# Attention in a three-phase transformer kernel: v is projected inside the next batch's first two head pairs, and the work around it is moved by one pair

### What does this kernel compute?

```python
def attention(q, k, v, mask):
    scores = jnp.einsum('bhqd,bhkd->bhqk', q, k) / jnp.sqrt(jnp.float32(HD))
    scores = scores * mask - 10000.0 * (1.0 - mask)
    probs = jax.nn.softmax(scores, axis=-1)
    return jnp.einsum('bhqk,bhkd->bhqd', probs, v)
ln_out = layernorm(hidden_states, ln1_s, ln1_b)
q, k, v = jnp.split(ln_out @ w_qkv + b_qkv, 3, axis=-1)
ctx = merge_heads(attention(split_heads(q), split_heads(k), split_heads(v), ltor_mask))
x = hidden_states + ctx @ w_ao + b_ao
ln_out = layernorm(x, ln2_s, ln2_b)
q = ln_out @ w_q + b_q
k, v = jnp.split(encoder_states @ w_kv + b_kv, 2, axis=-1)
ctx = merge_heads(attention(split_heads(q), split_heads(k), split_heads(v), cross_mask))
x = x + ctx @ w_co + b_co
```

### Which lines change?

Work moves in all five engines at once, and nothing is added or left out of the computation:

- The v projection of batch g is done in two halves behind the scores of pairs 0 and 1 of batch g itself, not in one piece at the end of step g-1; VectorE's bias additions follow each mask.
- x is turned at pair 2 and the context at pair 3. ScalarE scales y ahead of pair 2's exponentials, VectorE splits y behind pair 3's mask (before, pair 2's) and the context at pair 4.
- The q/k chunks are at pairs 4, 5, 6 and 7; those of 4, 5 and 7 stand right behind the scores. The output projection is split over pairs 5 and 6. The residual addition is at pair 6, the statistics at pair 7 and the normalisation at pair 0 of the next step.
- The placing of q's and k's rows waits per chunk, not per two chunks; the store of x comes between q's and k's rows of the second half, and the residual load behind them.
- GpSimd rounds the context after `cx`. In the step that changes over the weights, the third piece is rounded and split later.

```diff
@@ -72,7 +72,8 @@
     GROUPS = NH // HPG
     STACK_DMAS = 2 * 3 * HPG
     HALF_DMAS = 3 * HPG
-    QK_SLOTS = (3, 4, 6, 7)
+    QK_SLOTS = (4, 5, 6, 7)
+    EARLY = (4, 5, 7)
     CHUNKS = [(0, (0, 1)), (1, (0, 1)), (0, (2, 3)), (1, (2, 3))]
     NS = 4
 
@@ -210,14 +211,13 @@
             sp.dma_start(mask_raw[:, :, :], src.rearrange("(j p) k -> p j k", p=P)
                          ).then_inc(mask_loaded, DMA)
 
-        def stack(half, g):
-            n_qk_lo_made = counted_to(sp, NQK * g + 4 * half + 4)
+        def stack(half, kind, g):
+            n_qk_lo_made = counted_to(sp, NQK * g + 4 * half + 2 * kind + 2)
             n_scored = counted_to(sp, PAIRS * (g - 1) + 4 * half + 4)
             sp.wait_ge(ident_made, 1)
             sp.wait_ge(qk_lo_made, n_qk_lo_made)
             sp.wait_ge(scored, n_scored)
-            for kind in range(2):
-                stack_half(sp, half, kind, stacked[half])
+            stack_half(sp, half, kind, stacked[half])
 
         load_x(0, 0)
         sp.dma_start(lns[0][:, :], ln_s[0]).then_inc(ln_loaded, DMA)
@@ -253,13 +253,17 @@
                     sp.wait_ge(y_lo_made, g + 2)
                 load_x(g + 2, kinds[2])
             if not last:
-                stack(0, g + 1)
+                stack(0, 0, g + 1)
+                stack(0, 1, g + 1)
+                stack(1, 0, g + 1)
             if not first:
                 store(g - 1, (int(g > B) if isinstance(g, int) else kinds[0]))
+            if not last:
+                stack(1, 1, g + 1)
+            if not first:
                 sp.wait_ge(stored, DMA * g)
                 load_res(g, kinds[0])
             if not last:
-                stack(1, g + 1)
                 if more and kinds[2]:
                     sp.wait_ge(mask_made, g + 3 - B)
                     load_mask(masks[1][g + 2 - B])
@@ -372,10 +376,10 @@
         def step(g, cross_next=False, first=False, last=False, more=True):
             if not last:
                 round_y(g + 1)
-                if cross_next:
-                    round_c(g + 1)
             if not first:
                 round_cx(g - 1, isinstance(g, int) and g == 1)
+            if cross_next and not last:
+                round_c(g + 1)
             if isinstance(g, int) and g == B:
                 load_w(3)
                 pool.wait_ge(rows_loaded[1], 2 * DMA)
@@ -485,26 +489,26 @@
         def step(g, a, next_a, first=False, last=False, reload=False):
 
             for u in range(PAIRS):
-                if u == 7 and not last:
-                    round_qk(g + 1, 3, next_a)
+                if u in EARLY and not last:
+                    round_qk(g + 1, u - QK_SLOTS[0], next_a)
                 if u >= 2:
                     copy_probs(g, u - 2, first)
                 elif not first:
                     copy_probs(g - 1, PAIRS - 2 + u)
+                if u == 2 and not last:
+                    scale_y(g + 1, next_a)
                 exps(g, u, first)
                 if u in (0, 2) and not first:
                     copy_recip(g - 1, GROUPS - 2 + u // 2)
                 if u in (4, 6):
                     copy_recip(g, (u - 4) // 2)
-                if u == 1 and not last:
-                    scale_y(g + 1, next_a)
-                if u == 2 and next_a and not last:
+                if u == 3 and next_a and not last:
                     copy_c(g + 1)
-                if reload and u < 3:
-                    round_w(1, u)
-                if u in QK_SLOTS[:3] and not last:
-                    round_qk(g + 1, QK_SLOTS.index(u), next_a)
-                if last and u == 1:
+                if reload and u in (0, 1, 4):
+                    round_w(1, min(u, 2))
+                if u == 6 and not last:
+                    round_qk(g + 1, u - QK_SLOTS[0], next_a)
+                if last and u == 2:
                     mlp.scale_y(act, 0)
                 if last and u >= 4:
                     mlp.round_w(act, u - 4)
@@ -571,13 +575,12 @@
                     in1=qk_hi[:, n, :].bitcast(F32), op0=ALU.add, op1=ALU.subtract
                 ).then_inc(qk_lo_made, 1)
 
-        def bias_v_rows(g, par, first=False):
-            if not first:
+        def bias_v_rows(g, par, j, first=False):
+            if j == 0 and not first:
                 dve.wait_ge(pv_summed, GROUPS * (g - 1))
-            for j in range(NT):
-                dve.wait_ge(v_summed, NT * g + j + 1)
-                nc.vector.tensor_tensor(v[:, par, j, :], ps_p[:, j, :], bv_row[:, :], ALU.add
-                                        ).then_inc(v_made, 1)
+            dve.wait_ge(v_summed, NT * g + j + 1)
+            nc.vector.tensor_tensor(v[:, par, j, :], ps_p[:, j, :], bv_row[:, :], ALU.add
+                                    ).then_inc(v_made, 1)
 
         def make_mask(n, scored_before):
 
@@ -658,19 +661,20 @@
         norm_stats(1)
         normalise(1)
         dve.wait_ge(rows_loaded[0], 2 * DMA)
-        bias_v_rows(0, 0, True)
         make_mask(0, None)
         split_w(0, 3)
 
         def step(g, par, a, next_a, first=False, last=False, more=True, second=False, reload=False):
             for u in range(PAIRS):
-                if u == 0 and not first:
-                    if isinstance(g, int) and g == B:
+                mask_scores(g, u, first, a)
+                if u < NT:
+                    if u == 0 and isinstance(g, int) and g == B:
                         dve.wait_ge(rows_loaded[1], 2 * DMA)
-                    bias_v_rows(g, par, second)
-                mask_scores(g, u, first, a)
-                if u == QK_SLOTS[3] and not last:
-                    split_qk(g + 1, 3, next_a)
+                    bias_v_rows(g, par, u, first or second)
+                if u == 3 and not last:
+                    split_y(g + 1)
+                if u in EARLY and not last:
+                    split_qk(g + 1, u - QK_SLOTS[0], next_a)
                 if u == 1 and not first:
                     recips(g - 1, GROUPS - 1)
                 if u in (3, 5, 7):
@@ -679,29 +683,27 @@
                     scale_cx(g - 1, GROUPS - 2 + u // 2, False)
                 if u in (5, 7):
                     scale_cx(g, (u - 5) // 2, first)
-                if u == 2 and not last:
-                    split_y(g + 1)
-                if reload and u in (1, 2, 3):
-                    split_w(1, u - 1)
-                if u == 3 and next_a and not last:
-                    split_c(g + 1)
+                if u == 0 and not first and not last:
+                    normalise(g + 1)
+                if reload and u in (1, 2, 5):
+                    split_w(1, min(u - 1, 2))
                 if u == 4 and not first:
                     split_cx(g - 1)
-                if u in QK_SLOTS[:3] and not last:
-                    split_qk(g + 1, QK_SLOTS.index(u), next_a)
-                if more and u == 5:
+                if u == 4 and next_a and not last:
+                    split_c(g + 1)
+                if u == 6 and not first:
+                    add_res(g - 1)
+                if u == 6 and not last:
+                    split_qk(g + 1, u - QK_SLOTS[0], next_a)
+                if more and u == 7:
                     norm_stats(g + 2)
-                if u == 5 and not first:
-                    add_res(g - 1)
-                if more and u == 6:
-                    normalise(g + 2)
                 if last and u == 3:
                     mlp.split_y(dve, 0, 0)
                 if last and u >= 4:
                     mlp.split_w(dve, u - 4)
-                if isinstance(g, int) and g == G - 2 and u == 5:
+                if isinstance(g, int) and g == G - 2 and u == 6:
                     mlp.norm_stats(dve, 0)
-                if isinstance(g, int) and g == G - 2 and u == 6:
+                if isinstance(g, int) and g == G - 2 and u == 7:
                     mlp.normalise(dve, 0)
             if next_a and not last:
                 make_mask(g + 2 - B, g + 1)
...
+        def project_v(g, a, j):
...
+        def project_o(g, a, j, left=None):
...
@@ -852,48 +853,49 @@
         turn_x(0, True)
         for c in range(4):
             project_qk(0, c, 0)
-        project_v(0, 0)
-
-        def step(g, par, next_a, o_a, first=False, last=False):
+
+        def step(g, par, a, next_a, o_a, first=False, last=False):
 
             for u in range(PAIRS):
                 scores(g, u, first)
-                if u == 7 and not last:
-                    project_qk(g + 1, 3, next_a)
+                if u in EARLY and not last:
+                    project_qk(g + 1, u - QK_SLOTS[0], next_a)
+                if u < NT:
+                    project_v(g, a, u)
+                if u == 6 and not first:
+                    project_o(g - 1, o_a, 1, None if last else NQK * g + NQK + 3)
                 if u >= 2:
                     turn_probs(g, u - 2, first)
                 elif not first:
                     turn_probs(g - 1, PAIRS - 2 + u)
-                if u == 1 and not last:
```

(56 more changed lines are left out.)

### What did one profiled run look like?

The page is one execution under the profiler, slowest core; times in us unless marked ns, Lnnn a source line. Parts: engine busy times, 40 slices in busy tenths (PEclk is TensorE's granted clock), DMA queues, the critical chain, the costliest instruction groups (busy, mean ns, idle before and its releaser), DMA issues. The chain is left out here.

```text
span 1835.1 us, 32773 instructions
## 1 busy us (share of the span) xinstructions
PE 1610.8 (88%) x11072; PEld 1115.6 (61%) x11072; DVE 1164.6 (63%) x2301; ACT 966.7 (53%) x2062; POOL 321.7 (18%) x337
## 2 busy tenths in 40 slices
PE   4899999977888999879999999957999899999993
PEld 4787777766777777758888888832333333333320
DVE  5777777786888888764222222337787778868752
ACT  3666666665666666662111111203576566666674
POOL 4011111111111111112222222210112312212212
PEclk9899999989999999979999999977999999999997
DMA  7344444454544444442111012263565556546411
GB/s 208 68 99 103 105 103 104 113 149 109 143 120 121 121 118 112 95 170 86 35 35 35 34 34 67 75 138 72 120 169 136 138 148 152 135 133 167 115 57 60
DMA packets 139696, 197.29 MB, mean 108 GB/s; under 512 B 20432, under 2 KB 72280, under 8 KB 139576
## 3 DMA queue, kind: packets, MB, share of 16 engines
q1 hardware_dynamic: 134136, 180.79, 38.2%
q0 software_dynamic: 3104, 10.49, 1.9%
q10 hardware_dynamic: 2336, 4.46, 0.8%
HBM read 93.75 MB, written 42.73 MB: 74 GB/s over the span
## 5 line engine op out<-in xcount | busy, mean ns | idle before, releaser
L2167 DVE TENSOR_REDUCE style_mx<-style_ps_a 128x2 f32<-128x1024 f32 x256 | 308.7, 1221 | 55.3 <-PE style_ps_a L2396 53.3
L2009 ACT ACTIVATE style_probs<-style_ps_s 128x1024 f32<-128x1024 f32 x256 | 261.4, 1021 | 137.9 <-PE style_ps_s L2420 123.1
L454 ACT ACTIVATE attn_sc<-attn_sc,attn_neg_max 128x256 f32<-128x256 f32 x512 | 254.3, 503 | 82.1 <-DVE attn_neg_max L612 80.8
L1179 DVE TENSOR_TENSOR mlp_g_lo<-mlp_g,mlp_g_hi 128x512 fp32r<-128x512 f32 x64 | 53.9, 842 | 262.4 <-POOL mlp_g_hi L1067 262.4
L612 DVE CUSTOM_DVE_ANT_0 attn_sc<-attn_sc,attn_mask_add 128x256 f32<-128x256 f32 x512 | 207.0, 459 | 18.4 <-DVE attn_sc L601 0.2
L464 ACT ACTIVATE attn_probs_t<-attn_ps_t 128x1024 f32<-128x1024 f32 x128 | 130.9, 1023 | 144.7 <-PE attn_ps_t L825 144.5
L1128 ACT ACTIVATE mlp_g<-mlp_ps_h,mlp_b_col 128x256 f32<-128x256 f32 x128 | 53.7, 471 | 290.1 <-PE mlp_ps_h L1245 290.1
L2420 PEld LDWEIGHTS style_ps_s<-style_q_stack,style_k_stack 51*128 51x128 f32 x512 | 48.7, 186 | 240.1 <-ACT style_probs L2009 202.7
L825 PE MATMUL attn_ps_t<-attn_ident,attn_sc 128*128 128x128 f32 x1024 | 141.8, 284 | 28.2 <-ACT attn_probs_t L464 28.2
L2420 PE MATMUL style_ps_s<-style_q_stack,style_k_stack 51*128 51x512 f32 x512 | 130.7, 506 | 39.4 <-ACT style_probs L2009 24.9
L601 DVE TENSOR_TENSOR attn_sc<-attn_ps_s,attn_mask_mul 128x1024 f32<-128x1024 f32 x128 | 155.5, 1215 | 0.1
(11 more groups left out here) (212 smaller groups left out, 3461.6 us busy)
## 6 DMA issues: line engine op xcount, KB each, us to landing
attn_q_stack<-attn_qk_hi SPq DMA_DIRECT2D x256, 64.0 KB, 2.1
attn_k_stack<-attn_qk_hi SPq DMA_DIRECT2D x240, 64.0 KB, 2.0
style_qk_rows<-style_qk_hi SPq DMA_DIRECT2D x28, 512.0 KB, 2.8
style_q_stack<-style_qk_rows SPq DMA_DIRECT2D x32, 384.0 KB, 6.7
style_k_stack<-style_qk_rows SPq DMA_DIRECT2D x32, 384.0 KB, 9.3
attn_q_stack<-attn_qk_lo SPq DMA_DIRECT2D x128, 64.0 KB, 2.0
x<-attn_x_res SPq DMA_DIRECT2D x16, 512.0 KB, 3.0
attn_k_stack<-attn_qk_lo SPq DMA_DIRECT2D x120, 64.0 KB, 2.0
```

Of the source, the lines that this page charges most:

```text
L454: nc.scalar.activation(sc[:, u % NS, h, t, :], sc[:, u % NS, h, t, :], ACT.Exp, bias=neg_max[:, u % NS, h, t:t + 1], scale=-1.0, accum_out ...
L2009: nc.scalar.activation(probs[:, hg % 2, 2 * m:2 * m + 2, i, :], ps_s[:, :, :], ACT.Exp, scale=SCALE).then_inc(exped, 1)
L2167: nc.vector.tensor_reduce(mx[:, 2 * (m % 2) + i, m // 2 % 4::4], ps_a[:, half_of(b, key), :, :], axis=AX.X, op=ALU.max).then_inc(turn_read, 1)
```

### How fast was the old version?

| | before |
|---|---|
| time, median of 3 | 1836.21 us |
| the profiled execution, its own time | 1836.9 us |
| its span | 1835.1 us |
| TensorE matmul busy | 1610.8 us (88%) |
| VectorE busy | 1164.6 us (63%) |
| ScalarE busy | 966.7 us (53%) |
| GpSimd busy | 321.7 us (18%) |
| mean granted TensorE clock | 0.956 of full |

### What did the forecast say?

TensorE was taken as the longest engine, with some 4 us of waits in a step of about 47 us; waits filled, less a longer one ahead of the first q chunk, left about 20 us: 1816 us, range 1795 to 1841.

### Faster or slower?

The edit cost 3.6% of the run time.

The changed kernel took 1904.39 us, the median of four runs (1902.9 to 1906.7), against 1836.08 us before (the median of four runs now), a ratio of 1.036 with a 95% interval of 1.034 to 1.038. It is slower by 68 us, and not faster by 20 us, as forecast.

What follows compares the result with a forecast made beforehand.

Steps and rivals of the forecast that it cites:

- TensorE bounds the stretch and the waits are the most that can be won: TensorE, busy 91.5 of 100 us where the change acts; some 4 us of waits a step, some 65 us over sixteen.
- the residual's bias addition lets GpSimd round y just before VectorE is ready to split it: On GpSimd each step: the later residual load's bias addition, 2.37 us, was estimated to land just before VectorE could split y.
- The rival that was named: GpSimd's rounding of y queues behind the late residual bias: 2 to 3 us more every step, about 1850 us; slower, 0.18.
- the wait ahead of the first q chunk would grow to 3 to 4 us from the later turning: TensorE's wait for y, 1.56 us before, grows to 3 to 4 us, with lighter TensorE work beside an equally long chain.
- half of v in each light pair is a gain: Half of v, 2.8 us, in each of pairs 0 and 1 fills TensorE's wait behind VectorE's slower mask.
- the waits that it was to fill: TensorE's 0.91 us ahead of v and 1.68 us ahead of a score product in light pairs 0 to 2.
- The sum: Waits won less the growth ahead of the first q chunk: 1 to 2 us a step, about 20 us in all.
- the wait of 2.13 us taken off VectorE's chain: VectorE's wait for a half of v, 2.13 us, was to leave its chain once v stood in pairs 0 and 1.

### Why was the prediction wrong?

The prediction was 1816 us, a gain of about 20, from 1 to 2 us a step; measured was a loss of 68 us. The main cause is the place of one DMA in each step. The load of the residual was put behind all row placements of the step; GpSimd's bias addition waits for it in program order; and the rounding of y and, at the change of weights, the weight and bias loads stand behind that addition. This is shown from both sides: with the store and the residual's load put back, the changed kernel took 1856.2 us instead of 1904.4, and with the load alone moved, the old kernel took 1937.7 us instead of 1834.5. It is the queue behind the load and not the load's own time or traffic: with the load left late and GpSimd's addition put behind its roundings, the changed kernel took 1862.0 us. Putting store and load back gives 46.6 of the 68.3 us; of the other 21.7 us it is known where they lie, but not which of the other moves makes them.

Point by point:

- **That TensorE bounds the stretch and the waits are the most that can be won** held as a bound, but it says nothing of the other side: TensorE's busy time hardly moved (1610.8 to 1621.0 us), and most of the loss is waits.
- **That the residual's bias addition lets GpSimd round y just before VectorE is ready to split it** is the step that failed. It was an estimate with no row of VectorE's behind it and no margin. In one cross-attention step of the changed kernel's trace VectorE was ready 3.24 us earlier and stood still, and ScalarE had finished y 4.4 us before GpSimd began to round it. In five of the other steps VectorE stood only 0.93 us, but its mask had been held up by the same addition: there the last part of the mask took 2.56 to 2.58 us instead of 0.42, and TensorE waited 5.1 to 5.9 us all the same.
- **The rival that was named, the rounding of y queued behind the late bias addition, at 2 to 3 us a step and 1850 us in all, with slower at 0.18,** is what happened. Its price a step was about right: putting the addition behind the roundings took 2.7 us from a self-attention step and 1.8 from one of cross-attention. What it lacked is the next point, and that the gain which it was set against did not come.
- **What else GpSimd's order holds back** was left out of the sum. At the change of weights two pauses of TensorE grew from 5.96 to 18.55 us and from 8.22 to 17.62 us, some 22 of the 68 us, because the same addition stands ahead of the weight loads. With the residual's load put back, the change of weights took 111.1 us as before (112.8), not 133.2.
- **That the wait ahead of the first q chunk would grow to 3 to 4 us from the later turning** was about right for cross-attention: with the load put back it is 2.0 to 4.1 us there, and 1.9 to 2.2 in self-attention. All waits ahead of q chunks for y or the copied context then sum to 39.0 us between 100 and 780 us, against 14.4 us before. What was left out is the clock: in that run 18.7 of the 27.3 us that are still lost from the third to the last split of y are longer busy time of TensorE for the same work, at a granted clock of 0.93 and not 0.97. No run took the later turning away by itself, so it is not shown that it makes the remaining 21.7 us.
- **That half of v in each light pair is a gain** was not borne out. Done alone in the old kernel it left the time where it was: 1834.61 against 1834.56 us. It removed the waits that it was to fill, and new ones came up behind them: 24.6 us in which the first score product of each batch waits for k's rows, which v's 5.7 us had covered before. In the changed kernel the two waits to be filled are gone as well (0.73 us is TensorE's longest in the light pairs of the step that was read), and the rows of k cost 0.5 us only; whether v's place is worth something there no run shows.
- **The sum** does not follow from its terms either. The waits ahead of v and of a score product, 0.91 and 1.68 us, less a growth of the one ahead of the first q chunk from 1.56 to between 3 and 4 us, leave 0.15 to 1.15 us a step and not 1 to 2 (the wait of 2.13 us taken off VectorE's chain had no price of its own). And a cross-attention step stood for all sixteen, though in self-attention the wait ahead of the first q chunk was 0.4 to 0.6 us before.

Where the rest lies can be read from the profiles of the two changed kernels in which y no longer queues behind the addition (the order of GpSimd changed, and store and load put back): their six distances of cross-attention are 18 and 23 us longer than before the change, the seven of self-attention 0 and 7 us. Two steps stand out, those in which VectorE's loop turns: with the store and the load put back they took 50.3 and 53.6 us, about 4 us more each than their neighbours, and before they were no longer than them.

### What carries over to other kernels?

Before a DMA is moved later, list all that the engine waiting for it has queued behind that wait, in every stage of the program, and count the lateness for each of them and not for the transfer's own consumer; here the addition ended at 635.94 us, 21.6 us before the residual was wanted (VectorE added it at 657.54), while the rounding queued behind it had nothing to spare. An operation with slack belongs behind those without in an in-order engine, above all when it waits for a transfer. And work that seems to stand badly at the end of a step may be hiding the next step's transfers: ask what waits next once it is gone.

### What did the runs show of the hardware?

**The clock after a wait.** In the kernel before, the 24 products of the first q chunk took 2.97 us (from 587.44 to the next score product at 590.41), behind a wait of 1.56 us. In the changed kernel they took 4.53 us (588.42 to 592.95), behind a wait of 6.48 us. The first rows of that chunk in the changed kernel (timeline of TensorE):

```profile
588.42 0.58 PE L742 MATMUL attn_ps_p<-attn_y_hi,attn_w_hi 128*128 128x256 f32 x1 [6.48 <-ACT attn_x_ln L437]
588.81 0.41 PE L742 MATMUL attn_ps_p<-attn_y_hi,attn_w_lo 128*128 128x256 f32 x1
589.02 0.41 PE L742 MATMUL attn_ps_p<-attn_y_lo,attn_w_hi 128*128 128x256 f32 x1
...
592.95 1.04 PE L826 MATMUL attn_ps_t<-attn_ident,attn_sc 128*128 128x128 f32 x8
```

They start 0.21 us apart and not 0.12 as before, for the first fifteen of the 24: the granted clock was 0.50 from 588.4 to 591.6 us, the lower of its two levels, and 1.00 in the same chunk of the kernel before. So in this step the wait cost 1.56 us more than itself. The Trainium skill, page "TensorE: Matmul & The Clock Gate", section "What's actually happening", gives the two levels as 1.2 and 2.4 GHz, and the granted clock of 0.50 and 1.00 agrees.

**A jump that a wait had hidden.** VectorE runs two steps in each turn of its loops. Where a loop turns, the changed kernel shows it idle for nothing that the profile names (timelines of VectorE and TensorE):

```profile
673.95 1.22 DVE L604 TENSOR_TENSOR attn_sc<-attn_ps_s,attn_mask_mul 128x1024 f32<-128x1024 f32 x1 [3.38 <-issue]
675.23 0.74 PE L814 MATMUL attn_ps_s<-attn_k_stack,attn_q_stack 96*128 96x256 f32 x4 [3.02 <-DVE attn_sc L604]
```

Before, the same gap was there (2.35 us, put down to issue, ahead of the addition for v at 618.28 us), but VectorE would have waited for v at that place in any case. With the store and the residual's load put back, the two steps with such a turn took 50.3 and 53.6 us beside neighbours of 46.9 and 49.9. With v moved alone in the old kernel, it shows as 2.65 us at 619.62 us, and there it cost nothing: that step took 46.0 us beside neighbours of 48.1 and 45.9. That the jump is the cause of the gap is inferred from its place; no run took a loop away.

**GpSimd and VectorE at once.** While GpSimd adds the residual's bias, VectorE's mask slows down. With the store and the load put back, in the step read (timeline of VectorE):

```profile
586.46 2.18 DVE L613 CUSTOM_DVE_ANT_0 attn_sc<-attn_sc,attn_mask_add 128x256 f32<-128x256 f32 x1
588.57 0.41 DVE L613 CUSTOM_DVE_ANT_0 attn_sc<-attn_sc,attn_mask_add 128x256 f32<-128x256 f32 x1
```

The first began inside the addition of 585.97 to 588.35 us and ended 0.3 us behind it, after 2.18 us; the second took 0.41. It is not all of VectorE's work. In the kernel before, the multiplication of the scores out of PSUM ran wholly beside an addition at its usual 1.21 us, and the mask behind it did not (timelines of GpSimd and VectorE):

```profile
226.53 2.38 POOL L332 TENSOR_TENSOR attn_x_res<-attn_x_res,attn_bo_row 128x1024 f32<-128x1024 f32 x1 [16.64 <-DMA attn_x_res<-in_x]
226.61 1.21 DVE L601 TENSOR_TENSOR attn_sc<-attn_ps_s,attn_mask_mul 128x1024 f32<-128x1024 f32 x1
227.97 1.22 DVE L612 CUSTOM_DVE_ANT_0 attn_sc<-attn_sc,attn_mask_add 128x256 f32<-128x256 f32 x1
```

So GpSimd's addition is paid by VectorE as well where it meets the mask, whose inputs are both in SBUF, and not where it meets the multiplication or an idle VectorE. A rounding on GpSimd holds the mask, too: with the addition put behind the roundings, the mask at 601.33 us took 1.25 us beside the rounding of 601.14 to 602.31 us. The Trainium skill, page "Advanced Engine Details and Errata", section "Mode Summary", says that VectorE's second SBUF port is shared with GpSimd, so that GpSimd's instructions and VectorE's two-port ones block each other; the mask rows, which end 0.3 us behind GpSimd's, agree with such blocking, though no row names the port.
